# Reordering transposes in a batched cross-attention kernel: maxima first in their unit, head outputs ahead of the image values

**Profiler page.** How to read it: one execution, slowest core, us unless ns; L and a number is a source line. 1 busy time by engine, 2 the same in 40 slices (tenths; PEclk the granted TensorE clock), 3 DMA queues, 4 the chain that set the end, 5 groups by cost and what they waited for, 6 DMA issues and landing times.

```text
span 915.8 us, 24636 instructions
## 1 busy us (share of the span) xinstructions
PE 872.9 (95%) x6698; PEld 843.0 (92%) x6698; DVE 736.6 (80%) x3880; ACT 708.5 (77%) x2637; POOL 491.5 (54%) x578
## 2 busy tenths in 40 slices
PE   4579999999999999999999999999999999999995
PEld 4468999999999999999999999999999999999984
DVE  3747888888888889888888888888888888888983
ACT  3268888888788888788888888788888788888851
POOL 1645665555566655555665555566655555664210
PEclk9879999999999999999999999999999999999996
DMA  7534544544445454445544544454455445544310
GB/s 261 145 74 118 134 136 131 144 123 123 134 130 139 129 142 131 126 120 138 135 138 135 143 120 120 125 144 134 135 139 133 125 121 136 138 108 108 92 53 29
DMA packets 71256, 116.48 MB, mean 127 GB/s; under 512 B 15360, under 2 KB 45520, under 8 KB 71120
## 3 DMA queue, kind: packets, MB, share of 16 engines
q1 hardware_dynamic: 70592, 114.75, 46.2%
q10 hardware_dynamic: 528, 0.17, 0.1%
HBM read 41.79 MB, written 10.81 MB: 57 GB/s over the span
## 4 chain that ended last, share of the span: by engine, by line
PE 91%; DVE 4%; ACT 3%; issue 1%; DMA 0%; DVEq 0%; ACTq 0%
PE yP L525 31%; PE sharedP L394 18%; PE stP L511 9%; PE scoresP L486 8%; PE sharedP L419 4%; PE sharedP L454 4%; PE sharedP L437 4%; PE sharedP L439 3%; PE sharedP L460 2%; PE sharedP L441 2%; PE sharedP L423 2%; PE stP L498 2%; ACT prob L657 1%; PE sharedP L429 1%; PE sharedP L446 1%
## 5 line engine op out<-in xcount | busy, mean ns | idle before, releaser
L525 PE MATMUL yP<-rhs,probT 116*128 116x138 f32 x2560 | 353.6, 280 | 0.0
L657 ACT ACTIVATE prob<-scoresP,nm 128x116 f32<-128x116 f32 x1280 | 351.8, 364 | 0.0
L525 PEld LDWEIGHTS yP<-rhs,probT 116*128 116x128 f32 x2560 | 323.7, 189 | 1.5
L842 DVE SCALAR_TENSOR_TENSOR yp<-yP,prob 128x116 f32<-128x116 f32 x1280 | 276.9, 271 | 13.0 <-PE yP L525 12.7
L809 DVE TENSOR_REDUCE nm<-scoresP 128x4 f32<-128x464 f32 x320 | 202.3, 633 | 57.5 <-PE scoresP L486 57.3
L673 ACT ACTIVATE probT<-stP 116x512 f32<-116x512 f32 x320 | 193.4, 604 | 15.9 <-PE stP L511 15.9
L486 PE MATMUL scoresP<-ks,qs 96*128 96x240 f32 x640 | 136.7, 295 | 10.1 <-ACT prob L657 10.1
L511 PE MATMUL stP<-qs,ks 100*116 100x256 f32 x640 | 138.6, 298 | 0.8 <-ACT probT L673 0.7
L1053 POOL TENSOR_TENSOR clo<-cT,cvhi 128x464 fp32r<-128x464 f32 x32 | 37.7, 1178 | 143.9 <-DVE fsh L908 133.1
L486 PEld LDWEIGHTS scoresP<-ks,qs 96*128 96x128 f32 x640 | 102.1, 192 | 13.0 <-ACT prob L657 9.2
L842 DVE DVE_READ_ACCUMULATOR yp<-yP,prob 128x1 f32 x1280 | 103.3, 81 | 0.0
(11 more groups left out here) (135 smaller groups left out, 1795.8 us busy)
## 6 DMA issues: line engine op xcount, KB each, us to landing
xT<-in_xt SPq DMA_DIRECT2D x32, 384.0 KB, 3.4
qs<-qhi SPq DMA_DIRECT2D x128, 96.0 KB, 2.6
ks<-kdhi SPq DMA_DIRECT2D x128, 90.0 KB, 2.1
xn_both<-in_x SPq DMA_DIRECT2D x32, 320.0 KB, 3.2
out_y<-y_both SPq DMA_DIRECT2D x32, 320.0 KB, 2.6
qs<-qhi SPq DMA_DIRECT2D x128, 64.0 KB, 2.0
cT<-in_ctxt SPq DMA_DIRECT2D x32, 240.0 KB, 3.7
ks<-kdhi SPq DMA_DIRECT2D x128, 60.0 KB, 2.0
```

The costliest lines, as they stand in the source:

```text
L525: last = mm(yP[u % 2][:, q, h * YW:(h + 1) * YW], probT[:, u % 2, h, q * P:(q + 1) * P], rhs[b % 2][:, PAIR_AT[u], h * ZW:h * ZW + YW], st ...
L657: last = nc.scalar.activation(prob[:, u, k, :], sc[:, k, 0:T], ACT.Exp, bias=nm[:, u // HALF, k // 2, k % 2, u % HALF:u % HALF + 1])
L842: last = v.scalar_tensor_tensor(yp[:, 2 * q + h, :], yP[u % 2][:, q, at:at + T], 1.0, prob[:, u, 2 * q + h, :], ALU.mult, ALU.mult, accum_ ...
```

**Timings so far.**

| | before |
|---|---|
| time, median of 3 (lowest to highest) | 917.83 us (917.14 to 919.11) |
| the profiled execution: its time, its span | 917.71 us, 915.8 us |
| mean granted TensorE clock | 0.978 of full speed |
| busy: PE, DVE, ACT, POOL | 95%, 80%, 77%, 54% |
| chain that ended last | PE 91%, DVE 4%, ACT 3% |
| PE waiting in PEld L437 for DVE oTlo L943 | 5.8 us, 29 times |
| PEld L511 waiting for ACT probT L673 | 6.8 us, 34 times |
| two score matmuls (L486) right behind fp32 transposes; behind fp32r matmuls | 0.47 us; 0.39 us |

**Task.**

```python
q = heads(x @ W_q)                       # B=32, S=256, C=320, H=20, Dh=16
probs_t = softmax(q @ k_t.T * scale)     # text: 116 tokens
text_out = probs_t @ v_t
qsem = l2norm(probs_t @ text_ehs)        # per head, E=512
sem = qsem @ l2norm(ip_ehs).T            # 4 image tokens
probs_ip = softmax(q @ k_ip.T * scale + 0.5 * sem) * spatial_mask
out = (text_out + probs_ip @ v_ip) @ W_out + b_out + x
```

**Change tried.** There are three parts. The transposes of the maxima (`max_transposes`, and ScalarE's copy `max_rows`) go to the head of units 4 and 9, ahead of the bank piece; the order of the transposed scores and the products in these units becomes that of all the others. The head outputs are transposed before the image values are added to them in the same bank, where it was the other way round. The transposes of the third tile's head outputs move from TILE2 (unit 5) into PIP (unit 4), to columns 256 to 511 of the bank, and PIP waits for `on_done`.

```diff
--- before.py
+++ after.py
@@ -57,6 +57,7 @@
 NM_AT = PARTS * QUAD
 DEPTH = PARTS * QUAD + 4
 STACK_DMAS = 2 * PARTS
+TILE2_AT = S
 
 Q01, Q2, K_ROWS, K_TRANSPOSED, VG, PIP, TILE2, TILES01, OUT0, OUT1 = range(10)
 PIECES = [(K_ROWS, 1), (K_TRANSPOSED, 1), (OUT1, -3), (Q01, 2), (PIP, -2), (TILE2, -2), (TILES01, -2),
@@ -392,6 +393,21 @@
 
                 for n, (stationary, moving) in enumerate(operands):
                     last = mm(dst, stationary, moving, start=n == 0, stop=n == len(operands) - 1)
+                return last
+
+            def head_outputs(b, m, at):
+
+                for q in range(QB):
+                    last = mm(sharedP[0:ROWS[m], at + q * P:at + (q + 1) * P],
+                              on[b % 2][:, q, m * P:m * P + ROWS[m]], ident[:], start=m != 1 and q == 0, stop=False,
+                              is_transpose=True, skip_group_check=True)
+                return last
+
+            def add_image_values(par, m, at):
+
+                for n, (half, p) in enumerate(((0, pipThi), (1, pipThi), (0, pipTlo))):
+                    last = mm(sharedP[0:ROWS[m], at:at + S], vbd[par][:, half, m * P:m * P + ROWS[m]], p[:],
+                              start=False, stop=n == 2, skip_group_check=True)
                 return last
 
             def bank_piece(piece, b):
@@ -442,24 +458,18 @@
                                   stop=k == KE - 1, skip_group_check=True)
                 elif piece == PIP:
                     pe.wait_ge(pip_done, b + 1)
+                    pe.wait_ge(on_done, b + 1)
                     for q in range(QB):
-                        last = tr(sharedP[0:H * N_IP, q * P:(q + 1) * P], pip[par][:, q, :], ident[:])
-                elif piece in (TILE2, TILES01):
-                    if piece == TILE2:
-                        pe.wait_ge(on_done, b + 1)
-                        pe.wait_ge(vbd_ready, b + 1)
-                    tiles = (0, 1) if piece == TILES01 else (2,)
-                    for m in tiles:
-                        for n, (half, p) in enumerate(((0, pipThi), (1, pipThi), (0, pipTlo))):
-                            mm(sharedP[0:ROWS[m], m % 2 * S:m % 2 * S + S],
-                               vbd[par][:, half, m * P:m * P + ROWS[m]], p[:],
-                               start=m == tiles[0] and n == 0, stop=False, skip_group_check=True)
-                    for m in tiles:
-                        for q in range(QB):
-                            at = m % 2 * S + q * P
-                            last = mm(sharedP[0:ROWS[m], at:at + P], on[par][:, q, m * P:m * P + ROWS[m]],
-                                      ident[:], start=False, stop=True, is_transpose=True,
-                                      skip_group_check=True)
+                        tr(sharedP[0:H * N_IP, q * P:(q + 1) * P], pip[par][:, q, :], ident[:])
+                    last = head_outputs(b, 2, TILE2_AT)
+                elif piece == TILE2:
+                    pe.wait_ge(vbd_ready, b + 1)
+                    last = add_image_values(par, 2, TILE2_AT)
+                elif piece == TILES01:
+                    for m in (0, 1):
+                        head_outputs(b, m, m * S)
+                    for m in (0, 1):
+                        last = add_image_values(par, m, m * S)
                 else:
                     q = piece - OUT0
                     rows = slice(q * P, (q + 1) * P)
@@ -529,6 +539,8 @@
             for b in PASSES:
                 for s in range(UNITS):
                     piece, off = PIECES[s]
+                    if s % HALF == HALF - 1:
+                        max_transposes(b, s // HALF)
                     bank_piece(piece, b + off)
                     if b == -2 and s == 3:
                         ip_keys()
@@ -537,15 +549,10 @@
                     if b == -1 and s == 2:
                         ip_spread()
                     scores(*unit(b, s + 2))
-                    if s % HALF == HALF - 1:
-                        max_transposes(b, s // HALF)
-                        products(*unit(b, s - 7))
-                        if is_batch(b):
-                            pe.wait_ge(nmT_ready, 2 * b + s // HALF + 1)
-                        scores_transposed(*unit(b, s - 6))
-                    else:
-                        scores_transposed(*unit(b, s - 6))
-                        products(*unit(b, s - 7))
+                    if s % HALF == HALF - 1 and is_batch(b):
+                        pe.wait_ge(nmT_ready, 2 * b + s // HALF + 1)
+                    scores_transposed(*unit(b, s - 6))
+                    products(*unit(b, s - 7))
 
 
         @block.scalar
@@ -629,8 +636,8 @@
                 elif piece == PIP:
                     copy(pipThi[:], sharedP[0:H * N_IP, 0:S]).then_inc(pipT_high, 1)
                 elif piece == TILE2:
-                    copy(oThi[0:ROWS[2], 2, :], sharedP[0:ROWS[2], 0:S])
-                    copy(oTlo[0:ROWS[2], 2, :], sharedP[0:ROWS[2], 0:S]).then_inc(oT_done, 1)
+                    copy(oThi[0:ROWS[2], 2, :], sharedP[0:ROWS[2], TILE2_AT:TILE2_AT + S])
+                    copy(oTlo[0:ROWS[2], 2, :], sharedP[0:ROWS[2], TILE2_AT:TILE2_AT + S]).then_inc(oT_done, 1)
                 elif piece == TILES01:
                     copy(oThi[:, 0:2, :], sharedP[:, 0:2 * S].rearrange("p (m s) -> p m s", m=2)
                          ).then_inc(oT_done, 1)
@@ -696,10 +703,10 @@
             for b in PASSES:
                 for s in range(UNITS):
                     piece, off = PIECES[s]
+                    if s % HALF == HALF - 1:
+                        max_rows(b, s // HALF)
                     if piece in BEFORE_EXP:
                         bank_piece(piece, b + off)
-                    if s % HALF == HALF - 1:
-                        max_rows(b, s // HALF)
                     exp_unit(*unit(b, s + 1))
                     if s == 8:
                         roots(b - 1)
@@ -944,7 +951,7 @@
                                     oThi[:, 0:2, :].bitcast(f32), ALU.subtract).then_inc(bank_free, 1)
                 else:
                     dve.wait_ge(oT_done, 2 * b + 1)
-                    v.tensor_tensor(oThi[ROWS[2]:P, 2, :], sharedP[0:ROWS[2], 0:S],
+                    v.tensor_tensor(oThi[ROWS[2]:P, 2, :], sharedP[0:ROWS[2], TILE2_AT:TILE2_AT + S],
                                     oThi[0:ROWS[2], 2, :].bitcast(f32), ALU.subtract).then_inc(bank_free, 1)
 
             def output(b, q):
```

**Outcome.** The kernel now needs 3.0% more time.

| | before | after |
|---|---|---|
| time, median of 5 (lowest to highest) | 917.83 us (916.88 to 919.15) | 945.86 us (945.16 to 945.96) |
| ratio, 95% interval | | 1.0296 (1.0284 to 1.0308) |
| span of the profiled execution | 915.8 us | 943.3 us |
| mean granted TensorE clock | 0.978 | 0.976 |
| busy PE, DVE, ACT | 872.9, 736.6, 708.5 us | 888.7, 734.5, 715.1 us |

The change made the kernel 28 us slower. Only the order of work changed, and the granted clock is the same. The chain that ended last tells where to look: TensorE's part of it fell from 91% to 73% of the span, and VectorE, ScalarE and gaps took its place.

A forecast was written before the change was run, and what follows sets the result against it. TensorE was taken to bound the kernel, with units 4 to 7 of each batch decisive. A delay of 32 x 0.68 = 21.8 us, less about 2 for missed slack, gave 938 us, range 926 to 944.

The forecast's parts named there:

- TensorE waits for `probT` at the head of unit 4 and the image-probability transposes queue behind it: Head of unit 4: TensorE waits about 0.4 us, to 422.43, for ScalarE's probT; the other pieces queue behind it.
- VectorE has no slack between `pipThi` and the third tile's low part, and tiles 0 and 1 start on it: VectorE works without pause from pipThi to that low part; TensorE begins tiles 0 and 1 right behind; all moves by 0.68 us.
- the prediction's single path: Late pipThi delays VectorE's low part of the third tile, then TensorE's tiles 0 and 1, all by 0.68 us a batch.
- The delay of `pipThi`: ScalarE's pipThi copy, behind nmT, starts near 423.13 instead of 422.45: 0.68 us late per batch, 32 x 0.68 = 21.8 us.
- The link in between, from the maxima's transposes to `nmT`: From the start of the maxima's transposes to ScalarE's nmT copy takes 0.42 us, so nmT starts near 422.85.
- A deduction of 2 us for overlooked slack: About 2 us taken off the summed 21.8 us loss, for slack that may have been missed.
- The maxima of unit 9 cost nothing: The second turning of the maxima in each batch costs nothing, as ScalarE is nearly free ahead of it.
- Two switches from transposes to fp32r matmuls saved, about 0.08 us each, hidden by waits: Per batch on TensorE, two fp32-transpose-to-fp32r switches fewer, about 0.08 us each; ahead of the waits, so almost none counted.

**Why the prediction was right in direction and mechanism, and too low in size.**

**The cause.** TensorE stands empty at the head of unit 4, since the maxima's transposes wait for `probT`, and everything behind them in its queue comes late. So per batch the changed kernel starts the `pipThi` copy 0.93 us later, and VectorE, which has no slack behind it, hands this on to TensorE. Over 32 batches VectorE's wait for `pipThi` grew from 34.9 to 63.4 us, by 28.5 us, and the time by 28.0 us, from 917.83 to 945.86. Most of it, 24.2 us, comes with the maxima moved to the heads of their units and nothing else (942.38 us against 918.15 beside it); the third tile's transposes, which lengthen the piece that `pipThi` waits for, bring most or all of the other 3.5. Putting only unit 4's maxima back in the changed kernel left 924.52 us, and putting back the third tile's transposes as well left 919.13 us, the time of before.

Three paths lead from that wait to tiles 0 and 1, and VectorE's is the longest. TensorE's own lateness makes 0.27 us a batch, ScalarE's late next `probT` raises it to 0.49, and VectorE's late low part to 0.91. The steps are read from the starts of TensorE's products in units 5 and 6, after two edits of the changed kernel: with the image-probability transposes ahead of the maxima it took 926.67 us and only the 0.27 were left, and with VectorE's low part made earlier 933.19 us, with 0.49 left. That the step between these two is ScalarE's is read from the noted waits, not from a run of its own.

**TensorE waits for `probT` at the head of unit 4 and the image-probability transposes queue behind it: right.** The maxima's transposes need the bank that ScalarE is still reading. Before, TensorE did the image-probability transposes and scores in that time. With these transposes put back ahead of the maxima, and the maxima still ahead of the scores, the kernel took 926.67 us instead of 945.86. In that run TensorE came to unit 4's products as late as in the changed kernel, and 8.5 us of the loss stayed (926.67 - 918.15). So its own lateness is the smaller part; the larger one is that the work that releases the other engines stands behind the wait. I had put TensorE's wait at about 0.4 us, with its products done by 422.03; that is where its next transposes started, the profile has the products end at 422.19, and the idle time it notes in the changed kernel is 0.34 us. No term of the sum hung on this. The Trainium skill, on its page "Perfetto Trace Analysis", section "Optimization Strategy", says to find the gaps on the engine that limits and then the semaphore each one waits for. This trace bears it out only when the second step is repeated: TensorE's new gap ahead of tiles 0 and 1 (14.0 us in 32) names VectorE, VectorE's gap (63.4 us) names ScalarE's `pipThi`, and from this one the chain of waits leads to the transposes in TensorE's own queue and to `probT` ahead of them.

**VectorE has no slack between `pipThi` and the third tile's low part, and tiles 0 and 1 start on it: right.** The distance from `pipTlo` to that low part was 2.74 us before and after. When VectorE did the low part ahead of its weighted sums, with everything on TensorE unchanged, the time fell from 945.86 to 933.19 us. It did not fall further, as the prediction's single path would have it, because of the two shorter ones beside it.

**The delay of `pipThi`: 0.68 us a batch was forecast, it was 0.93. This term of the sum was mis-sized,** and with it the time, 938 us against 945.86, outside the range of 926 to 944. Two things were missing in it:
- TensorE started again 0.15 us after `probT` ended (434.07 to 434.22), where I took 0.05 us, which makes 0.10 us more. The 0.15 us could have been read in the kernel before: there too `probT` ended at 422.38 and the same transposes started at 422.53.
- I let `pipThi` follow `nmT` as soon as ScalarE was free, 0.28 us after it. It followed 0.44 us after it, since the bank piece had grown by the two head-output transposes of the third tile and ScalarE had to wait for the last of them. With the maxima moved alone, where the piece holds two transposes and not four, it was 0.27 us.

The prediction counted the moved transposes nowhere. The link in between, from the maxima's transposes to `nmT`, was forecast at 0.42 us and took 0.41. The sum with both is 0.68 + 0.10 + 0.16 = 0.94 us, and 32 x 0.94 = 30 us; 28.0 were measured.

**A deduction of 2 us for overlooked slack: wrong.** The rise of VectorE's wait, 28.5 us, came out at the end as 28.0.

**The maxima of unit 9 cost nothing: right.** The kernel that keeps only this and the new order inside the bank pieces (tested together, not each alone) took 919.13 us, 1.0005 (0.9996 to 1.0015) of the time before.

**Two switches from transposes to fp32r matmuls saved, about 0.08 us each, hidden by waits: right that nothing shows, but there is less to hide than I took.** The gain behind the transposes is paid in front of them. The timeline of TensorE in the kernel after has both cases, an fp32r piece behind the products of unit 4 and transposes behind those of unit 8:

```profile
435.38 1.10 PE L535 MATMUL yP<-rhs,probT 116*128 116x138 f32 x8
436.23 0.48 PE L409 MATMUL sharedP<-pipThi,vbd 80*64 80x256 f32 x2
...
446.77 1.10 PE L535 MATMUL yP<-rhs,probT 116*128 116x138 f32 x8
447.71 0.38 PE L508 MATMUL stP<-ident,nm_parts 128*20 128x128 f32 x2
```

From the start of the products to the next piece it takes 0.85 us where this is fp32r and 0.94 us where it is transposes. With transposes at the head of a piece, the 0.09 us are lost right there, so that no net saving is shown.

**What to carry to other kernels.**

Where an in-order engine is to wait, look at what stands behind the wait in its queue, not only at how long it waits: TensorE's own lateness was worth 0.27 us a batch, some 8.5 of the 28 us, and the rest came because the four transposes behind the wait were what ScalarE and, through it, VectorE were waiting for. Before work is added to a piece whose end releases another engine, check whether that engine already waits for it, or will once something else moves. A chain of handovers that already meets its next start within 0.1 us, as VectorE's low part met tiles 0 and 1 here (0.06 us), leaves nothing to absorb a delay. The 0.93 us by which `pipThi` was late came out as 0.91 us at unit 6's products. So sum the delay link by link, with the reaction of each engine and with the last instruction of each piece as the releasing one.

**What the runs showed of the hardware that was not expected.**

- At the head of unit 4 TensorE began the maxima's transposes 0.15 us after ScalarE's `probT` ended (434.07 to 434.22 in the changed kernel; 429.43 to 429.58 with VectorE's low part made earlier). Behind VectorE's low part its transposes began after 0.05 us (438.63 to 438.68), and behind the `probT` of the next unit its transposed scores also after 0.05 us (436.99 to 437.04). So neither transposes nor a release by ScalarE as such make the 0.15 us; what does stays open.
- Transposes directly behind the value products started 0.94 us after them, fp32r matmuls 0.85 us. I had seen only the cost on the other side, fp32r matmuls behind transposes.
